# A feed-forward stage: scaled chunks written as int8 by VectorE, diagonals on GpSimd, and jobs moved to other chunk steps

**Trace summary.** The page is one execution under the profiler, slowest core; times in us unless marked ns, Lnnn a source line. Parts: engine busy times, 40 slices in busy tenths (PEclk is TensorE's granted clock), DMA queues, the critical chain, the costliest instruction groups (busy, mean ns, idle before and its releaser), DMA issues. The chain is left out here.

```text
span 2287.8 us, 58237 instructions
## 1 busy us (share of the span) xinstructions
PE 2068.4 (90%) x19590; PEld 1573.2 (69%) x19591; DVE 1479.9 (65%) x4201; ACT 1148.9 (50%) x2573; POOL 980.0 (43%) x1089
## 2 busy tenths in 40 slices
PE   6999999999989998999899999997978888887776
PEld 5888888888879995556566666656757787733333
DVE  5777777777756665595233333334876777678776
ACT  4767776777634442366122222224444555466664
POOL 3555554445300002344566666652223434216764
PEclk9999999999879898999999999998988999999997
DMA  4110010111000003040122222227730000000001
GB/s 140 33 32 31 31 31 31 32 35 35 21 9 10 9 11 114 1 193 28 63 87 87 87 87 87 87 74 269 242 138 9 10 7 7 8 1 10 19 9 37
DMA packets 120639, 128.81 MB, mean 56 GB/s; under 512 B 77665, under 2 KB 95202, under 8 KB 119266
## 3 DMA queue, kind: packets, MB, share of 16 engines
q1 hardware_dynamic: 105122, 87.12, 12.4%
q0 software_dynamic: 13824, 37.77, 5.2%
q10 hardware_dynamic: 1600, 2.72, 0.4%
HBM read 96.11 MB, written 27.26 MB: 54 GB/s over the span
## 5 line engine op out<-in xcount | busy, mean ns | idle before, releaser
L544 ACT ACTIVATE xa_prob<-xa_neg_s,xa_neg_max 128x256 f32<-128x256 f32 x512 | 228.8, 501 | 143.2 <-DVE xa_neg_max L421 143.1
L1925 PE MATMUL ex_ps_h<-moew_w,ex_xT 128*128 x576 | 273.1, 597 | 1.6 <-DVE ex_xT L1973 1.6
L421 DVE CUSTOM_DVE_ANT_0 xa_neg_s<-xa_ps_s,xa_mask 128x256 f32<-128x256 f32 x512 | 193.5, 420 | 45.5 <-PE xa_ps_s L621 41.4
L1973 DVE COPY ex_xT<-ex_ps_x 128x256 f32<-128x256 f32 x144 | 61.2, 425 | 247.1 <-PE ex_ps_x L1932 247.1
L1904 POOL DMA_INDIRECT ex_xg<-xn_rows,moe_in_row x144 | 139.6, 970 | 105.4 <-PE ex_ps_x L1932 96.3
L1958 ACT ACTIVATE ex_act_g<-ex_ps_h 128x256 f32<-128x256 f32 x144 | 55.3, 384 | 234.5 <-PE ex_ps_h L1925 234.5
L1909 POOL DMA_INDIRECT expert_outs<-moe_y,moe_out_row x144 | 142.1, 987 | 61.0 <-ACT moe_y L1962 59.1
L1939 PE MATMUL ex_ps_y<-moew_xw,ex_gT 128*128 x576 | 148.4, 380 | 1.2 <-DVE ex_gT L1983 1.2
L1925 PEld LDWEIGHTS ex_ps_h<-moew_w,ex_xT 128*128 128x128 f32 x576 | 98.7, 191 | 72.0 <-issue 72.0
L2562 PE MATMUL ff_ps_y<-ffw_h,ffw_tap 128*128 128x512 f32 x256 | 127.7, 622 | 13.6 <-DVE ff_y L2420 13.6
L368 POOL TENSOR_TENSOR xa_qz<-xa_q,xa_in_pair 128x256 fp32r<-128x256 f32 x128 | 74.4, 612 | 141.8 <-DVE xa_q L469 141.8
(11 more groups left out here) (325 smaller groups left out, 5420.7 us busy)
## 6 DMA issues: line engine op xcount, KB each, us to landing
xa_ctxT<-in_ctxT_dram SPq DMA_DIRECT2D x32, 512.0 KB, 3.5
xb_ctx_rows<-in_ctx_rows_dram SPq DMA_DIRECT2D x32, 512.0 KB, 3.7
xb_expert_y<-expert_outs SPq DMA_DIRECT2D x32, 512.0 KB, 4.3
moew_w<-in_moe_w_dram SPq DMA_DIRECT2D x8, 1024.0 KB, 12.1
xn_rows<-rs_xn SPq DMA_DIRECT2D x8, 512.0 KB, 2.9
moew_xw<-in_moe_w_dram SPq DMA_DIRECT2D x8, 512.0 KB, 20.3
out_dram<-g_x SPq DMA_DIRECT2D x7, 512.0 KB, 2.9
g_x<-in_x_dram SPq DMA_DIRECT2D x2, 1536.0 KB, 15.2
```

Source lines behind the costliest of these rows:

```text
L421: ins = nc.vector.tensor_tensor_reduce(neg_s[:, u % 4, g, :], ps_s[j][:, g * S:(g + 1) * S], mask[:, b, :], -1.0, 3e38, ALU.add, ALU.min, ...
L544: ins = nc.scalar.activation(prob[:, u % 4, i, :], neg_s[:, u % 4, i, :], ACT.Exp, bias=neg_max[:, u % 4, i:i + 1], scale=-1.0)
L1925: mm = nc.tensor.matmul(ps_h[1 - par][:, :], xT[:, 1 - par, k, :], c.w1[:, own, k, :], start=(k == 0), stop=(k == KC - 1))
```

**Starting point.**

| | value |
|---|---|
| time, median of 3 | 2288.04 us |
| the profiled execution: its own time, its span | 2289.65 us, 2287.8 us |
| busy share of the span: PE, DVE, ACT, POOL | 90%, 65%, 50%, 43% |
| the feed-forward stage, about | 2001 to 2288 us |
| POOL, scaling chunks (L2378), 56 instructions | 74.1 us, 1323 ns each |
| POOL, rounding chunks (L2386), 56 instructions | 68.8 us, 1229 ns each |
| ACT, writing the bf16 chunks (L2517), 64 instructions | 45.3 us, 711 ns each |
| ACT, diagonals (L2528 and L2534), 32 instructions each | 10.1 us each, 386 ns each |

**Computes.**

```python
def act_quant(x):
    scale = 127.0 / jnp.clip(jnp.max(jnp.abs(x), axis=-1, keepdims=True), 1e-05)
    return jnp.clip(jnp.round(x * scale), -128, 127) / scale
...
h = bit_linear(x, w1)                  # 256 -> 1024, act_quant of x, three-valued weights
h = depthwise_conv1d(h.transpose(0, 2, 1), conv_w, conv_b).transpose(0, 2, 1)
h = jax.nn.silu(h)
return bit_linear(h, w2)               # 1024 -> 256, act_quant of h over its 1024 values
```

**Modification.**

- GpSimd no longer scales and rounds chunks. VectorE multiplies a chunk by its scale straight into an int8 tile of four buffers (`whole`), in one instruction, and ScalarE copies that to bf16. The last group goes the same way; last_scaled is gone.
- The two sets of diagonals are made on GpSimd, no longer on ScalarE.
- Each job outside the chunks (statistics, normalise, scale, transposes, copies out of PSUM, the second linear layer, the update of X) is given its own value of f on each engine. The transposes of the maxima and the scale's product share one PSUM bank (ps_b), those of the input another (ps_x); ps_o holds two tiles of tokens per bank. `size` has four buffers, and VectorE's maximum follows one chunk step later.

The diff, cut:

```diff
@@ -2330,7 +2330,8 @@
         back_b = ph.sb("back_b", [P, 2, W])
         scale_b = ph.sb("scale_b", [P, 2, W])
         y = ph.sb("y", [P, 2, FC, W])
-        peak, size = ph.sb("peak", [P, 2, W]), ph.sb("size", [P, 2, W])
+        peak, size = ph.sb("peak", [P, 2, W]), ph.sb("size", [P, 4, W])
+        whole = ph.sb("whole", [P, 4, W], mybir.dt.int8)
         hq = ph.sb("hq", [P, 2, FC, W], BF16)
         ps_h = [ph.ps(f"h{i}") for i in range(2)]
         ps_y = [ph.ps(f"y{i}") for i in range(2)]
...
@@ -2368,23 +2369,23 @@
         @block.gpsimd
         def _(pool):
             def step(s, par):
-                for f in range(FC):
-                    if f == 2 and live(s, n) and later(s):
+                q = s - 2
+                if live(s, n):
+                    if later(s):
                         feed.inverse_std(pool, nc, s)
-                    g, j = (s - 2 if f >= 6 else s - 3), (f - 6) % FC
-                    if live(g, n - 1):
-                        gp = (par + (f < 6)) % 2
-                        pool.wait_ge(scale_ready, g + 1)
-                        nc.gpsimd.tensor_tensor(y[:, gp, j, :], y[:, gp, j, :], scale_b[:, gp, :], ALU.mult)\
-                            .then_inc(scaled, 1)
-                    g, j = (s - 2 if f >= 7 else s - 3), (f - 7) % FC
-                    if live(g, n - 1):
-                        gp = (par + (f < 7)) % 2
-
-
-                        pool.wait_ge(scaled, FC * g + j + 1)
-                        nc.gpsimd.tensor_tensor(y[:, gp, j, :], y[:, gp, j, :],
-                                                rounding[:, 0:1].to_broadcast([P, W]), ALU.add).then_inc(rounded, 1)
+                    pool.wait_ge(scale1_ready, s + 1)
+                    wait(pool, back_done, s)
+                    for i in range(G):
+                        ins = nc.gpsimd.tensor_tensor(diag1[:, i, :], c.ident[:, :],
+                                                      back1[:, i:i + 1].to_broadcast([P, P]), ALU.mult)
+                    ins.then_inc(diag1_ready, 1)
+                if live(q, n):
+                    pool.wait_ge(scale2_ready, q + 1)
+                    wait(pool, scale_done, q)
+                    for i in range(G):
+                        ins = nc.gpsimd.tensor_tensor(diag2[:, i, :], c.ident[:, :],
+                                                      scale2[:, i:i + 1].to_broadcast([P, P]), ALU.mult)
+                    ins.then_inc(diag2_ready, 1)
             tile_steps(pool, step, n=n, lag=4)
 
...
@@ -2416,25 +2417,31 @@
                     if live(g, n):
                         yp = (par + 1 + (f < 2)) % 2
                         dve.wait_ge(taps_done, FC * g + j + 1)
-                        wait(dve, hq_ready, FC * (g - 2) + j + 1)
+                        wait(dve, rounded, FC * (g - 2) + j + 1)
                         V.scalar_tensor_tensor(y[:, yp, j, :].rearrange("p (b t) -> p b t", t=T),
                                                h[:, j % 4, :, 1:T + 1], cw[:, j, 1:2],
                                                ps_y[j % 2][:, :].rearrange("p (b t) -> p b t", t=T),
                                                ALU.mult, ALU.add).then_inc(y_ready, 1)
                     if f == 0 and live(s, n) and later(s):
                         feed.statistics(dve, nc, s)
-                    if f == 1 and live(s, n) and later(s):
                         feed.aggregates(dve, nc, s)
-                    if f == 3 and live(s, n) and later(s):
+                    if f == 2 and live(s, n) and later(s):
                         wait(dve, xr_ready, s)
                         feed.normalise(dve, nc, s)
-                    if f == 4 and live(s, n) and later(s):
+                    if f == 3 and live(s, n) and later(s):
                         wait(dve, diag1_ready, s)
                         feed.scale(dve, nc, s)
-                    if f == 5 and live(q, n):
+                    if f in (3, 5) and live(last, n):
+                        half = (f - 3) // 2
+                        dve.wait_ge(o_done, G * last + 2 * half + 2)
+                        for i in (2 * half, 2 * half + 1):
+                            V.scalar_tensor_tensor(X[:, last * G + i, :], ps_o[half][:, (i % 2) * E:(i % 2 + 1) * E],
+                                                   back2[:, par, i:i + 1], X[:, last * G + i, :],
+                                                   ALU.mult, ALU.add).then_inc(x_updated, 1)
+                    if f == 6 and live(q, n):
                         dve.wait_ge(peak_done, q + 1)
...
@@ -2444,95 +2451,70 @@
...
+                    g, j = s - 3 - (1 if f < 1 else 0), (f - 1) % FC
                     if live(g, n):
-                        yp = (par + 1 + (f < 4)) % 2
+                        gp = (par + (f >= 1)) % 2
+                        dve.wait_ge(scale_ready, g + 1)
+                        wait(dve, hq_ready, FC * g + j - 3)
+                        V.tensor_tensor(whole[:, j % 4, :], y[:, gp, j, :], scale_b[:, gp, :], ALU.mult)\
+                            .then_inc(rounded, 1)
+                    g, j = unit(s, f, 5)
+                    if live(g, n):
+                        yp = (par + 1 + (f < 5)) % 2
                         dve.wait_ge(size_ready, FC * g + j + 1)
                         if j == 0:
                             wait(dve, peak_done, g - 1)
...
-                    if f in (1, 2) and live(last, n):
-                        for i in (2 * f - 2, 2 * f - 1):
-                            dve.wait_ge(o_done, G * last + i + 1)
-                            V.scalar_tensor_tensor(X[:, last * G + i, :], ps_o[i % 2][:, 0:E], back2[:, par, i:i + 1],
...
-
-            def last_scaled():
-                g, gp = n - 1, (n - 1) % 2
-                dve.wait_ge(scale_ready, n)
-                for j in range(FC + 1):
-                    if j < FC:
-                        V.tensor_tensor(y[:, gp, j, :], y[:, gp, j, :], scale_b[:, gp, :], ALU.mult).then_inc(scaled, 1)
-                    if j > 0:
-                        dve.wait_ge(scaled, FC * g + j)
...
+            tile_steps(dve, step, n=n, lag=4)
 
...
             def step(s, par):
-                q = s - 2
+                q = s - 3
...
-                    if f == 6 and live(q, n):
-                        act.wait_ge(scale_done, q + 1)
-                        wait(act, scaled, FC * (q - 1))
-                        nc.scalar.activation(scale_b[:, par, :], ps_b[:, :], ACT.Copy).then_inc(scale_ready, 1)
...
                     g, j = unit(s, f, 4)
                     if live(g, n):
                         act.wait_ge(silu_ready, FC * g + j + 1)
-                        wait(act, peak_ready, FC * g + j - 1)
-                        nc.scalar.activation(size[:, j % 2, :], y[:, (par + 1 + (f < 4)) % 2, j, :], ACT.Abs)\
+                        wait(act, peak_ready, FC * g + j - 3)
+                        nc.scalar.activation(size[:, j % 4, :], y[:, (par + 1 + (f < 4)) % 2, j, :], ACT.Abs)\
                             .then_inc(size_ready, 1)
...
-                    g, j = s - 3, f
+                    g, j = s - 3 - (1 if f < 2 else 0), (f - 2) % FC
                     if live(g, n):
-                        gp = 1 - par
+                        gp = (par + (f >= 2)) % 2
                         act.wait_ge(rounded, FC * g + j + 1)
-
-                        nc.scalar.activation(hq[:, gp, j, :], y[:, gp, j, :], ACT.Identity,
-                                             bias=rounding[:, 1:2]).then_inc(hq_ready, 1)
-                    if f == 5 and live(s, n):
+                        if isinstance(s, int):
+                            wait(act, o_done, G * (g - 1))
+                        nc.scalar.activation(hq[:, gp, j, :], whole[:, j % 4, :], ACT.Copy).then_inc(hq_ready, 1)
+                    if f == 0 and live(q, n):
+                        act.wait_ge(scale_done, q + 1)
+                        nc.scalar.activation(scale_b[:, 1 - par, :], ps_b[:, :], ACT.Copy).then_inc(scale_ready, 1)
+                    if f == 4 and live(s, n):
...
                         ins.then_inc(xr_ready, 1)
-                        wait(act, back_done, s)
-                        for i in range(G):
-                            ins = nc.scalar.activation(diag1[:, i, :], c.ident[:, :], ACT.Copy, scale=back1[:, i:i + 1])
-                        ins.then_inc(diag1_ready, 1)
-                    if f == 5 and live(q, n):
-                        act.wait_ge(scale2_ready, q + 1)
-                        wait(act, scale_done, q)
-                        for i in range(G):
-                            ins = nc.scalar.activation(diag2[:, i, :], c.ident[:, :], ACT.Copy, scale=scale2[:, i:i + 1])
-                        ins.then_inc(diag2_ready, 1)
+                    if f in (5, 6) and live(s, n):
+                        if f == 5:
+                            wait(act, h_done, FC * (s - 1))
+                        act.wait_ge(xT_done, KC * s + f - 4)
```

(98 more changed lines are left out.)

**Effect.** The kernel now needs 1.3% less time.

The kernel after takes 2258.24 us (median of four runs, 2257.53 to 2260.57) against 2288.07 us before: a ratio of 0.9873, with a 95% interval of 0.986 to 0.9886. The span of the profiled execution fell from 2287.8 to 2256.7 us, by 31.1 us.

A forecast was written before the change was run, and what follows sets the result against it. The prediction took a loop of waits and GpSimd's slowing of VectorE to bound the last stage. About 30 us from seven steps and 6 us net at the end, about 36 us less, 2 us allowed for stalls: 2254 us, range 2238 to 2272.

The forecast's parts named there:

- What bounds the stage before: Last stage: no engine full; a loop of waits stops the chunks once per 33.62 us step, and GpSimd slows VectorE.
- GpSimd's slowing and the swap on VectorE: Steady step: ending GpSimd's slowing takes 5.5 us off VectorE; 8 scalings at about 0.60 us add 4.8, leaving it near 26.
- At about 29 us: Steady step after the change: set by the fuller of VectorE and TensorE in each f, at about 29 us.
- 4 to 4.5 us less over seven steps, about 30 us: Steps of the last stage: each 4 to 4.5 us shorter, over seven steps about 30 us in all.
- The end gains as well: Last group: VectorE's pass, about 6 us, replaces GpSimd's on the path; less about 4 us extra scalings, 6 us net.
- The way to a slower time: VectorE holds every chunk job in order; its waits could stop chunks: step 35 us, time 2296 us; slower 0.06.

**Why the prediction was right, and where it was not.**

The main cause: with each job in its own chunk step, VectorE hardly waits any more. In a steady step it stood for 7.2 us before and 0.4 us after, while its work grew only from 26.4 to 27.5 us, so the step fell from 33.6 to 27.8 us. That the work grew so little is the end of GpSimd's slowing, which pays for most of the scalings that VectorE took over.

The halves of the change, with all diagonals on ScalarE: moving the chunk scaling from GpSimd to VectorE alone, in the old order, made the kernel 31 us slower (2319.2 against 2288.2 us). Spreading the jobs alone, with GpSimd still scaling groups 0 to 5, made it 14 us faster (2274.0 us). Both together reach 2255.0 us. On a full VectorE GpSimd's work costs time in full: with 14 us of work per step that nothing reads added on GpSimd to the kernel after, VectorE's busy time grew by 5.8 us per step, the step by 6.0 and the kernel by 41 us. Each half was run in one placement of the scalings, and the many moves of the new order were not run one by one; which of them matter most stays open.

- **What bounds the stage before: right.** The prediction said that no engine was full and that a loop of waits (the input quantised on VectorE, copied and transposed on ScalarE and TensorE, copied back) stopped the chunks once per step. VectorE was busy 78% of a step before, 99% after. It shows best where the loop was made longer: with the chunks alone moved, ScalarE's copy of a chunk waited for VectorE, the rounded copy of the next input came 4.7 us after its scale, and VectorE stood 9.74 us at one maximum instead of 4.74.
- **GpSimd's slowing and the swap on VectorE: right in kind, the sum 1.4 us off.** The prediction took 5.5 us of GpSimd's slowing off VectorE and put 4.8 us of scalings on, leaving it "near 26 us per step"; it measured 27.45. The mis-sized term is the maxima. 930 ns is the length of one as recorded; the 490 ns set against it is a piece of the chain that ended last, which shows only a part of the instruction. The same maximum, at 2038.15 us, is recorded with 690 ns. So the maxima gave back 1.35 us per step (13.0 to 10.3 us in two steps), not 3.1; the normalisations gave 2.35 (7.9 to 3.2), as said, and the scalings start 0.60 us apart, as said. With 1.35 for the maxima the prediction's sum comes to 27.5 us. GpSimd's diagonals slow some maxima still: 739 ns on average, 682 with the diagonals back on ScalarE, where VectorE's work in a step is 26.9 us.
- **"At about 29 us": 27.8.** It was to be set by VectorE or TensorE, whichever was fuller in each chunk step; VectorE alone set it. The time came out near by two misses that partly cancel: VectorE has 1.4 us more work than forecast, and 0.4 us of standing where 29 us beside 26 would leave 3. TensorE, expected near 27 us, fell to 24.4: its granted clock in a steady step went from 0.95 to 1.00, and a stretch at the lower of the two levels (1.2 and 2.4 GHz) was gone. In one step of the kernel before, four matmuls of the convolution's taps took 3.54 us at a granted clock of 0.50, near twice the 1.88 us of the next four; they began 1.3 us after TensorE had stood 2.3 us for the last maximum. What that clock cost before was not isolated. It does not set the steady step after, in which TensorE waits for VectorE.
- **"4 to 4.5 us less over seven steps, about 30 us": 29.1 us.** A steady step gave 5.8 us, more than said; the first two intervals, in which GpSimd had worked 1.6 and 12.4 us and not 20.9, gave 1.7 and 3.0, the third 7.3. (33.62 less 29 is 4.6, a little more than the prediction's own range per step.) That the sum is so close is partly luck: more per step than forecast, over six intervals that are not alike, where seven equal ones had been reckoned.
- **"The end gains as well", 6 us net: 1.5 us. This step failed.** The prediction took GpSimd's pass over group 6, 18 us long, for the path to the last group's scale, and VectorE's pass of about 6 us for its replacement; less 4 us for VectorE's extra scalings in the step without new input, its figures give 8 us, of which it took 6. What was wrong: it counted the 12 us between the two passes as time that comes free. GpSimd's pass ran beside a second path that was nearly as long: the last maxima, their transposes and the small products. The factors for the last diagonals were ready only at 2261.90 us (2260.59 + 1.31), and the diagonals began at 2263.53, so behind them GpSimd's pass held up only another 1.6 us. The second path stayed. From the last y to the first scaling of the last group it took 17.24 us before and 17.96 after. From the transposes to the diagonals it fell from 5.94 to 2.76 us. But the transposes came 9.67 us after the last y instead of 7.18, and from the start of the diagonals to the first scaling it took 5.53 us instead of 4.12, as GpSimd needs 2.74 us for the diagonals where ScalarE took 1.26. Most of both losses comes with the diagonals on GpSimd: with these back on ScalarE, the transposes came 7.60 us after the last y (VectorE then has no wait for group 6's scale, 1.45 us in the kernel after), the first scaling 15.50 us after it, and from the last normalisation to the end it took 81.66 us instead of 83.56. Even so that is a gain of 3.4 us over the kernel before, not 6. From the first scaling to the end nothing much is gained either, 20.15 us before and 19.89 after: one instruction per chunk instead of two, but VectorE stands 2.88 us for the second linear layer of group 6.
- **The way to a slower time** was VectorE holding every chunk in order and stopping at its new waits for the second linear layer and for the scale, 35 us a step. In the spread order the steady step has no such wait. With the chunks moved in the old order a step took 41 us, worse than feared, by another wait: ScalarE's copy behind VectorE, not VectorE's own.

On the slowing, the Trainium skill, "SBUF — State Buffer", section "Who interferes with whom", states that a VectorE instruction with two SBUF inputs contends with a GpSimd instruction that reads SBUF, that a tensor_scalar can too, and that one with at most one SBUF input otherwise does not. The runs agree: with 14 us of work per step that nothing reads added on GpSimd the maximum of two SBUF tiles went from 739 to 1101 ns, the scaling from 682 to 924, and a normalisation, a tensor_scalar, from 405 to 647, while the product with an input in PSUM stayed at 679.

**What to carry to other kernels.**

Moving work onto an engine can lengthen a step even when it relieves that engine of a slowdown, here from 33.6 to 41 us: look at who, in each program's order, will then wait behind the moved job, and move that neighbour in the same change. Ask first whether the receiving engine stands idle at waits; end those by giving each job its own slot, and only then does a cheaper instruction on it become time. And treat the last group apart: what overlaps in the steady steps stands in single file at the end. A long pass on the path there is worth only what it lies behind the next longest path, here 1.6 us of 18, beside what it slows on that path.

**What the runs showed of the hardware that was not expected.**

- Writing int8 from two fp32 inputs costs VectorE nothing extra: 679 ns for 128x512 with GpSimd nearly idle (the kernel after with its diagonals back on ScalarE), against 682 for an fp32 maximum. ScalarE read the int8 chunk in 622 ns; the fp32 one, with a constant taken off, took 707.
- GpSimd's work also stretches VectorE's smallest instructions: a product on 128x4 took 978 ns instead of 170 while GpSimd scaled chunks.
- The slowing depends on VectorE's instruction: beside work on GpSimd that nothing reads (instructions of 1.37 and 1.60 us) one maximum took 1.52 us, and the product with an input in PSUM behind it, which ran wholly beside the second of them, its usual 0.68.
- GpSimd needs 569 to 590 ns for a 128x128 diagonal block, ScalarE 386.
